# Masked attention over a graph: adjacency in whole row blocks, 14 of 24 tiles turned by the DMA crossbar, and V as the streamed operand

## What was changed

The adjacency ring goes from 4 slots of 3072 columns to 2 slots of 6144 columns, so each load carries one block of 128 rows whole; the first block comes in six pieces of 1024 columns with a semaphore each. Which tiles the crossbar turns goes from (2, 2) of four to (2, 2, 3) of four over the units of 1024 columns, that is 14 of a pair's 24 tiles in place of 12; the turned planes get a ring of 10 of their own (they shared 6 with the planes to be turned, which now have 7), and their products are 4 steps later. In multiply_tile the probabilities become the stationary operand: for each 128 columns and each block, one matmul streams V's high and low part side by side (256 columns) against the high probabilities, and one streams V's high part (128 columns) against the low ones. There were 6 matmuls of 256 columns for a tile; there are 4 of 256 and 4 of 128. The output now comes unturned, in two halves, so copy_out_t and turn_out are gone and finish makes four VectorE operations in place of two. The turned rows of the next pair go through ps_pt in place of ps_out.

```diff
-ADJ_RING = 4
-ADJ_UNITS = 3
+ADJ_RING = 2
+ADJ_UNITS = 6
 PT_RING = 4
-PLANE_RING = 6
+PLANE_RING = 7
+TURNED_RING = 10
 X_RING = 3
 X_BLOCKS = 8
-DMA_TILES = (2, 2)
+DMA_TILES = (2, 2, 3)
 PROB_SLOTS = 16
...
-    SPLIT_HI = {2: STEPS + 1, 3: STEPS + 3}
-    SPLIT_LO = {2: STEPS + 1, 3: STEPS + 3}
+    SPLIT_HI = {1: STEPS + 1, 2: STEPS + 1, 3: STEPS + 3}
+    SPLIT_LO = {1: STEPS + 1, 2: STEPS + 1, 3: STEPS + 3}
     SEND = STEPS + 1
     TURN = STEPS + 4
     PV_PE = TURN + 3
-    PV_DMA = STEPS + 11
-    COPY = PV_DMA + PER_UNIT * UNITS + 1
-    TURN_OUT = COPY + 2
-    FINISH = TURN_OUT + 1
+    PV_DMA = STEPS + 15
+    FINISH = PV_DMA + PER_UNIT * UNITS + 3
     Q_TURN = 18
     Q_SCALE = 19
...
-        return a >= PER_UNIT - DMA_TILES[u % 2]
+        return a >= PER_UNIT - DMA_TILES[u % len(DMA_TILES)]
...
+    rows_tile = {j: sum(STEPS * i + TURN + PER_UNIT * u + a < STEPS * (j - 1) + Q_TURN for i, u, a in pe_tiles)
+                 for j in range(1, PAIRS)}
+    rows_of_tile = {t: j for j, t in rows_tile.items()}
...
-        v_hi = sb("v_hi", [P, N], F16)
-        v_lo = sb("v_lo", [P, N], F16)
+        v_pair = sb("v_pair", [P, N // P, 2, P], F16)
         ut_hi = sb("ut_hi", [P, N], F16)
         ut_lo = sb("ut_lo", [P, N], F16)
 
         probs = sb("probs", [P, PROB_SLOTS, UNIT], F32)
         adj_in = sb("adj_in", [P, ADJ_RING, ADJ_UNITS, UNIT], I32)
         planes = sb("planes", [P, PLANE_RING, 2, CH_TILE, 2, P], F16)
-        planes_t = sb("planes_t", [P, PLANE_RING, 2, CH_TILE, 2 * P], F16)
+        planes_t = sb("planes_t", [P, TURNED_RING, 2, CH_TILE, 2 * P], F16)
...
-            return ps_scores[:, 1, :2 * P] if j == 0 else ps_out[:, (j + 1) % 2, 0, :]
+            return ps_scores[:, 1, :2 * P] if j == 0 else ps_tile(rows_tile[j])[:, :2 * P]
...
+            def load_first_adj(u):
+
+                sp.dma_start(adj_in[:, 0, u], blocks_of(adj)[0, 0, :, u * UNIT:(u + 1) * UNIT]
+                             ).then_inc(first_adj_loaded[u], 16)
...
-                block, first = k * ADJ_UNITS // UNITS, k * ADJ_UNITS % UNITS * UNIT
                 s = k % ADJ_RING
                 if k >= ADJ_RING:
                     sp.wait_ge(masked_done, ADJ_UNITS * (k - ADJ_RING + 1))
                 sp.dma_start(adj_in[:, s].rearrange("p t n -> p (t n)"),
-                             blocks_of(adj)[block // X_BLOCKS, block % X_BLOCKS, :, first:first + ADJ_UNITS * UNIT]
+                             blocks_of(adj)[k // X_BLOCKS, k % X_BLOCKS]
                              ).then_inc(adj_loaded[s], 16)
 
             def turn_planes(j, u, a):
                 d = dma_tile[j, u, a]
-                s = d % PLANE_RING
                 sp.wait_ge(plane_lo_done, d + 1)
-                if d >= PLANE_RING:
-                    sp.wait_ge(pv_done, place[dma_tiles[d - PLANE_RING]] + 1)
-                sp.dma_start_transpose(planes_t[:, s].rearrange("p h c (b m) -> p (h c b) m", m=P),
-                                       planes[:, s].rearrange("p h c b k -> p (h c b k)")
-                                       ).then_inc(planes_turned[s], 16)
+                if d >= TURNED_RING:
+                    sp.wait_ge(pv_done, place[dma_tiles[d - TURNED_RING]] + 1)
+                sp.dma_start_transpose(planes_t[:, d % TURNED_RING].rearrange("p h c (b m) -> p (h c b) m", m=P),
+                                       planes[:, d % PLANE_RING].rearrange("p h c b k -> p (h c b k)")
+                                       ).then_inc(planes_turned[d % TURNED_RING], 16)
...
-            for k in range(ADJ_RING):
-                load_adj(k)
+            for u in range(UNITS):
+                load_first_adj(u)
+            load_adj(1)
...
-                    pe.wait_ge(ut_lo_done, HALF)
-                if j >= 3:
-                    pe.wait_ge(out_ready, j - 2)
+                    pe.wait_ge(vt_copied, HALF)
+                if j >= 1 and rows_tile[j] >= 2:
+                    pe.wait_ge(pt_lo_done, rows_tile[j] - 1)
                 for b in range(2):
...
+                if t in rows_of_tile:
+                    pe.wait_ge(h_scaled, 2 * rows_of_tile[t] + 2)
...
-                    pe.wait_ge(planes_turned[d % PLANE_RING], 16 * (d // PLANE_RING + 1))
-                    s, high, low = d % PLANE_RING, planes_t[:, :, 0], planes_t[:, :, 1]
+                    pe.wait_ge(planes_turned[d % TURNED_RING], 16 * (d // TURNED_RING + 1))
+                    s, high, low = d % TURNED_RING, planes_t[:, :, 0], planes_t[:, :, 1]
                 else:
                     t = pe_tile[j, u, a]
                     pe.wait_ge(pt_lo_done, t + 1)
@@ -451,13 +468,15 @@
                     high, low = (x.rearrange("p s c b m -> p s c (b m)") for x in (pt_hi, pt_lo))
                 for c in range(CH_TILE):
                     ch = (PER_UNIT * u + a) * CH_TILE + c
-                    v = slice(ch * P, (ch + 1) * P)
-                    hi, lo = high[:, s, c, :], low[:, s, c, :]
-                    acc = ps_out[:, j % 2, 0, :]
-                    nc.tensor.matmul(acc, v_hi[:, v], hi, start=(p == first_of[j] and c == 0), stop=False)
-                    nc.tensor.matmul(acc, v_lo[:, v], hi, start=False, stop=False)
-                    last = nc.tensor.matmul(acc, v_hi[:, v], lo, start=False,
-                                            stop=(p == last_of[j] and c == CH_TILE - 1))
+                    for b in range(2):
+                        rows_of = slice(b * P, (b + 1) * P)
+                        acc = ps_out[:, j % 2, b, :]
+                        first = p == first_of[j] and c == 0 and b == 0
+                        final = p == last_of[j] and c == CH_TILE - 1 and b == 1
+                        nc.tensor.matmul(acc, high[:, s, c, rows_of], v_pair[:, ch].rearrange("p h d -> p (h d)"),
+                                         start=first, stop=False)
+                        last = nc.tensor.matmul(acc[:, :D], low[:, s, c, rows_of], v_pair[:, ch, 0, :],
+                                                start=False, stop=final)
...
-            def turn_out(j):
-                pe.wait_ge(out_t_copied, j + 1)
-                for b in range(2):
-                    last = nc.tensor.transpose(ps_out[:, j % 2, 1, b * P:(b + 1) * P], out_t[:, b * P:(b + 1) * P],
-                                               ident[:])
-                last.then_inc(out_turned, 1)
...
+                    for jj, u in at(G, PV_DMA + a, PER_UNIT, UNITS):
+                        if crosses(u, a):
+                            multiply_tile(jj, u, a)
                     for jj, u in at(G, PV_PE + a, PER_UNIT, UNITS):
                         if not crosses(u, a):
                             multiply_tile(jj, u, a)
-                    for jj, u in at(G, PV_DMA + a, PER_UNIT, UNITS):
-                        if crosses(u, a):
-                            multiply_tile(jj, u, a)
-                for jj, _ in at(G, TURN_OUT, 1, 1):
-                    turn_out(jj)
...
-                    act.wait_ge(planes_turned[s], 16 * (d // PLANE_RING))
+                    e = d - PLANE_RING
+                    act.wait_ge(planes_turned[e % TURNED_RING], 16 * (e // TURNED_RING + 1))
...
-            def copy_out_t(j):
-                act.wait_ge(pv_done, last_of[j] + 1)
-                if j >= 1:
-                    act.wait_ge(out_turned, j)
-                nc.scalar.activation(out_t[:], ps_out[:, j % 2, 0, :], ACT.Copy, scale=v_unscale[:, 0:1]
-                                     ).then_inc(out_t_copied, 1)
...
+                if k == 0:
+                    dve.wait_ge(first_adj_loaded[t], 16)
+                else:
+                    dve.wait_ge(adj_loaded[s], 16 * (k // ADJ_RING + s))
...
+                nc.vector.reciprocal(plain_inv[:, b:b + 1], row_sum[:, b:b + 1]).then_inc(inverse_ready, 1)
+                dve.wait_ge(inverse_ready, 2 * j + b + 1)
+                nc.vector.tensor_scalar(inv_sum[:, j % 2, b:b + 1], plain_inv[:, b:b + 1], v_unscale[:, 0:1], None,
+                                        ALU.mult).then_inc(inv_ready, 1)
 
             def finish(j):
-                dve.wait_ge(out_turned, j + 1)
+
+                dve.wait_ge(pv_done, last_of[j] + 1)
                 dve.wait_ge(inv_ready, 2 * j + 2)
                 if j >= 1:
                     dve.wait_ge(out_stored, 16 * j)
                 for b in range(2):
                     last = nc.vector.scalar_tensor_tensor(
-                        out=out_sb[:, b, :], in0=ps_out[:, j % 2, 1, b * P:(b + 1) * P],
-                        scalar=inv_sum[:, j % 2, b:b + 1], in1=x_pair(j)[:, b, :], op0=ALU.mult, op1=ALU.add)
+                        out=half_out[:, b, :], in0=ps_out[:, j % 2, b, D:], scalar=inv_sum[:, j % 2, b:b + 1],
+                        in1=x_pair(j)[:, b, :], op0=ALU.mult, op1=ALU.add)
+                last.then_inc(half_ready, 1)
+                dve.wait_ge(half_ready, j + 1)
+                for b in range(2):
```

(43 more changed lines are left out.)

## The computation

```python
x, adj = ...                     # x (6144, 128) float32, adj (6144, 6144) int32, about 0.26% ones
h = maximum(layernorm(x), 0)
scores = einsum('md,de,ne->mn', h, weight, input)      # weight (128, 128), input (6144, 128)
scores = where(adj > 0, scores, -2**32 + 1)
out = x + softmax(scores / 0.07, axis=1) @ input
```

## The kernel as it stood

| what | value |
|---|---|
| time, median of 3 runs | 948.72 us (947.9 to 948.79) |
| the profiled execution: its own time, its span | 947.57 us, 945.7 us |
| PE (TensorE matmul) busy | 913.4 us, 97% |
| PEld (TensorE weight load) busy | 663.1 us, 70% |
| DVE (VectorE) busy | 814.0 us, 86% |
| ACT (ScalarE) busy | 712.9 us, 75% |
| POOL (GpSimd) busy | 517.2 us, 55% |
| adjacency loads | 96 of 1536 KB, 7.3 us from issue to landing (median) |
| DMA transposes | 288, 6.5 us from issue to landing (median) |
| DMA over 18 to 28 us, when only adjacency is being loaded | 429 GB/s |
| longest wait of PE in all, on the mask-add of VectorE | 12.5 us, 10 times |
| transposes' issue queue waiting for GpSimd's low planes | 352.5 us, 197 times |

### One profiled run, no edit

The page is one execution under the profiler, slowest core; times in us unless marked ns, Lnnn a source line. Parts: engine busy times, 40 slices in busy tenths (PEclk is TensorE's granted clock), DMA queues, the critical chain, the costliest instruction groups (busy, mean ns, idle before and its releaser), DMA issues. The chain is left out here.

```text
span 945.7 us, 19245 instructions
## 1 busy us (share of the span) xinstructions
PE 913.4 (97%) x6507; PEld 663.1 (70%) x6507; DVE 814.0 (86%) x1523; ACT 712.9 (75%) x1544; POOL 517.2 (55%) x798
## 2 busy tenths in 40 slices
PE   4859999999999999999999999999999999999997
PEld 3326777777777777777777777777777777777776
DVE  4899889889988888898898988888888988998863
ACT  4457778777777877777877777877777877777786
POOL 1117656556566466565565565664665655656444
PEclk9999999999999999999999999999999999999999
DMA  9569999999999999999999999999999999999856
GB/s 309 193 229 234 262 264 250 251 251 247 278 264 253 267 267 280 256 264 267 263 285 274 275 252 266 268 249 279 269 260 269 243 277 242 276 252 272 160 102 114
DMA packets 328752, 237.24 MB, mean 251 GB/s; under 512 B 306256, under 2 KB 315600, under 8 KB 316368
## 3 DMA queue, kind: packets, MB, share of 16 engines
q1 hardware_dynamic: 328656, 236.04, 101.7%
HBM read 157.35 MB, written 3.15 MB: 170 GB/s over the span
## 5 line engine op out<-in xcount | busy, mean ns | idle before, releaser
L363 POOL TENSOR_TENSOR planes<-probs,planes 128x256 f16<-128x256 f32 x576 | 416.1, 744 | 362.1 <-ACT planes L545 362.1
L707 DVE CUSTOM_DVE_ANT_0 probs<-ps_scores,adj_in,s_unscale 128x1024 f32<-128x1024 f32 x288 | 368.4, 1279 | 18.5 <-issue 0.9
L553 ACT ACTIVATE probs<-probs,exp_bias 128x1024 f32<-128x1024 f32 x288 | 331.9, 1152 | 15.9 <-DVE exp_bias L721 15.9
L534 ACT CAST pt_hi<-ps_pt 128x512 f16<-128x512 f32 x288 | 167.9, 583 | 183.3 <-PE ps_pt L433 181.8
L727 DVE TENSOR_TENSOR pt_lo<-ps_pt,pt_hi 128x512 f16<-128x512 f32 x288 | 197.6, 686 | 86.3 <-ACT pt_hi L534 85.4
L417 PE MATMUL ps_scores<-ut_hi,h_hi 128*128 128x512 f16 x576 | 219.0, 380 | 17.4 <-DVE unit_max L707 12.5
L419 PE MATMUL ps_scores<-ut_hi,h_lo 128*128 128x512 f16 x576 | 219.0, 380 | 0.0
L418 PE MATMUL ps_scores<-ut_lo,h_hi 128*128 128x512 f16 x576 | 218.8, 380 | 0.0
L690 DVE TENSOR_SCALAR adj_in<-adj_in 128x1024 f32<-128x1024 int32 x288 | 216.2, 751 | 0.0
L545 ACT CAST planes<-probs 128x256 f16<-128x256 f32 x576 | 203.3, 404 | 0.1
L433 PEld LDWEIGHTS ps_pt<-ident,probs 128*128 128x128 f32 x1152 | 144.2, 141 | 53.4 <-issue 0.7
(11 more groups left out here) (67 smaller groups left out, 667.9 us busy)
## 6 DMA issues: line engine op xcount, KB each, us to landing
adj_in<-adj SPq DMA_DIRECT2D x96, 1536.0 KB, 7.3
planes_t<-planes SPq DMA_TRANSPOSE x288, 6.5
x_in<-x SPq DMA_DIRECT2D x6, 512.0 KB, 4.0
probs<-v SPq DMA_DIRECT2D x6, 512.0 KB, 6.7
y<-out_sb SPq DMA_DIRECT2D x24, 128.0 KB, 3.0
w_sb<-w SPq DMA_DIRECT2D x1, 64.0 KB, 3.5
```

What stands on the lines that cost most here:

```text
L363: last = nc.gpsimd.tensor_tensor(planes[:, s, 1, :, b, :], p, planes[:, s, 0, :, b, :], ALU.subtract)
L553: nc.scalar.activation(piece, piece, ACT.Exp, bias=exp_bias[:, b:b + 1], scale=1.0, accum_out=unit_sum[:, b, u:u + 1]).then_inc(exp_done[b ...
L707: nc.vector.tensor_tensor_reduce(out=probs[:, slot[j, b, u], :], in0=ps_scores[:, n % 2, :], in1=adj_in[:, n // ADJ_UNITS % ADJ_RING, n % ...
```

## On the chip

Run time went up by 2.1%.

The changed kernel takes 968.46 us (median of 4 runs, 966.42 to 972.54) against 948.75 us for the one before. The ratio is 1.0214, with a 95% interval of 1.0181 to 1.0247. It is slower by about 20 us; 930 us had been forecast. The profiled execution took 970.28 us, with a span of 968.5 us.

The account below looks back on a forecast made before the run. TensorE was taken as the bound: 948.7 us less 26 us (1.1 us a pair over 24 pairs) is 923, and a third of a possible 23 us for weight loads brings it to 930 us, range 917 to 960 us.

Parts of the forecast that it names:

- TensorE bounds the kernel before: Steady stretch: TensorE is busy 38.00 of 38.00 us at full clock, so its work per pair sets the time.
- It should just fit: DMA per pair: 14 transposes with the adjacency make 35.5 us against TensorE's 35.8 us, so DMA keeps up.
- The saving of two turned tiles: TensorE, each pair: two tiles fewer to turn, 0.88 us a pair, 21 us in all.
- The output's turns: TensorE, end of each pair: two turns of the output go, 0.22 us a pair, 5 us in all.
- products of equal cost: multiply_tile on TensorE: streamed columns stay equal, six of 256 against four of 256 and four of 128.
- The weight load: 128-column products on TensorE: up to 0.065 us of load unhidden, 0.01 us each, 23 us in all; a third likely.
- The rival named as the strongest: 128-column products: a float16 load blocks about 0.08 us, 58 us in all, giving 980 us; slower overall had chance 0.32.

## Looking back

### Why the prediction was wrong

**The main cause.** The kernel is slower because 14 transposes a pair and the adjacency together ask more of the DMA side, with all of them on one issue queue, than it delivers in the time of TensorE's work. By the page of the profile, the kernel moves 249.99 MB; less 3.1 MB of V and 1.4 MB of instructions that is 10.2 MB a pair. At the 36.2 us a pair that TensorE needs (the spacing of the output stores with half the adjacency left out) it would take about 283 GB/s. Over 300 to 700 us the changed kernel got 269 GB/s, and its pair lasts 38.1 us. That this is what costs is shown by three runs. With only half the adjacency loaded and every transpose kept, the kernel took 933.76 us. With 12 crossbar tiles in place of 14, it took 953.66 us. With 1536 KB loads in four slots and 12 slots for the planes (half of V was left out of SBUF to make room, and its products read the other half twice), so that neither VectorE waited for adjacency nor ScalarE for a plane slot, it took 988.01 us, and TensorE waited for turned tiles instead.

The issue queue shows the same limit most directly. Over 300 to 700 us it stood for 1.0 us in gaps in the changed kernel, with planes that were ready 6.9 us (median) before their transpose was issued. It stood for 78.8 us with 12 crossbar tiles, for 92.5 us with half the adjacency, and for 1.0 to 1.1 us in three kernels with 14 tiles, the whole adjacency and other ring lengths, of 968.37 to 990.25 us. Issuing alone does not fill it: a pair has 14 transposes of at least 1.23 us and a few loads of 0.57 us, some 19 us of 38. The rest is time in which an issue takes longer, up to 9.7 us, as behind a load that has not landed.

**TensorE bounds the kernel before.** Right, but it was not the only engine near its end. The kernel before moved 267 GB/s at a DMA share of 108.6% (the time of all packets added up, over the time of 16 engines). Two kernels that do wait for DMA, with 14 crossbar tiles and the same 1536 KB loads on one queue, stand at 108.7% and 109.3% with 260 and 264 GB/s. Its issue queue stood in gaps for only 21.5 us of the 400 from 300 us on. So the kernel before already had little DMA time to spare, and the trace said so. It was not used in the forecast. The waits view hides it: it gives 352.5 us of waiting for low planes to the issue queue, but all gaps of that queue in the whole run come to 140 us.

**"It should just fit": the step that failed.** The forecast added 15 transposes that took 63.7% of 35 us, 1.5 us each, to adjacency at 429 GB/s, 14.7 us a pair, and got 35.5 us for a pair against TensorE's 35.8. Both prices were read where the other transfer was absent, in the drain and at the start. Together they need more. The changed kernel's pair takes 38.1 us and, with 1536 KB loads, 39.2 us. The same sum for 12 transposes gives 32.6 us, which would leave 4.2 us without work for DMA in each pair of 36.8 us of the kernel before; its DMA share was 1.09 over 300 to 700 us, and the gaps of its issue queue come to 2.0 us a pair. That comparison could have been made beforehand. The Trainium skill puts the fabric's ceiling at 435 GB/s (page "DMA: Bandwidth & Descriptors", section "Where 436 GB/s comes from"). This case agrees within 3% where plain loads run alone: 423 to 445 GB/s over 18 to 28 us in the kernel before, the changed one and those of the experiments. The mix with transposes never came near it on one queue: 260 to 271 GB/s.

**The saving of two turned tiles, 21 us.** Right in size where DMA leaves it free: 933.76 us with half the adjacency against 953.04 us with 12 tiles is 19 us. In the kernel as changed none of it arrives; the change is 15 us slower than the same kernel with 12 tiles (953.66 us).

**The output's turns, 5 us, and products of equal cost.** With 12 crossbar tiles and four adjacency slots put back, which leaves the streamed V, the kernel took 953.04 us: 4.9 us slower (ratio 1.0048, interval 1.0033 to 1.0063) where 5 us of gain had been counted. The products cost 0.660 us a tile in place of 0.655. The two turns of the output, 0.22 us a pair, did go. The first turn after the scores waits a little, 0.235 us in place of 0.216. That turn now shares ps_pt with the turned rows of the next pair, which ScalarE has to fetch first; that this is its reason is read from the program and from a small wait for ScalarE in the changed kernel (4.6 us, 19 times), and was not tried apart.

**The weight load, up to 23 us, of which 7 were taken as likely.** It costs nothing of the kind. A 128-column product gives way after 0.056 us on average (552 of them over 216 us, beside 559 of 256 columns at 0.109 us, in the kernel with 12 crossbar tiles). The Trainium skill gives two figures for products of 128 columns, about 81 ns each in a sustained stream with weight loads and about 56 ns for the isolated gap (page "TensorE: Matmul & The Clock Gate", section "Back-to-back issue gap"). Here, where such products alternate with ones of 256 columns, the trace stands with the shorter figure, and the measurement decides. The rival named as the strongest, a blocking weight load with 980 us, therefore named the right direction with the wrong mechanism: that the measured time lies on its side of 948 us is luck.

**Whole-block loads.** They had been given no price. With 14 tiles they are worth about 20 us: with 12 plane slots in both, the kernel took 968.37 us with whole blocks and 988.01 us with four slots of 3072 columns; with 7 plane slots it is 968.46 against 990.25 us, the latter at a lower granted clock (0.979). With 12 tiles they change nothing (953.66 and 953.04 us), as TensorE sets the pace there.

**What stays open.** The limit is not the bytes alone. With the loads issued by ScalarE, on a second queue, the same transfers ran at 279 GB/s in the mean for 114 us with TensorE full, where the best 114 us of the changed kernel have 274; but they stalled before and after, and that execution took 1113.34 us in all. On one queue this mix got 260 to 271 GB/s over 400 us. Whether the DMA engines, packet size, the transposes' own handling or the order in which one queue holds transposes behind a load sets it was not separated. Sending the loads five steps earlier in the same queue is no test of it: there the queue stood still for masks (1041.46 us).

### What to carry to other kernels

Price a DMA transpose next to the loads it will run beside, not in a drain where it runs alone. Before moving work to a DMA queue, look for gaps in that queue's own timeline and for data that is ready before its transfer is issued: the kernel before had gaps of 21.5 us in 400, and with two more transposes a pair they were gone, at 15 us more than with the two turns left to TensorE. A wait that a view gives to the queue is not yet a gap. When a wait disappears and the time stays, look for the next place where the same shortage shows: here it stood at the adjacency, the plane ring or the turned tiles, whichever ring was short, and it went only with two transposes a pair or half the adjacency taken away.

### What the runs showed of the hardware

- Loads of 24 KB a row in place of 12 KB lowered the DMA share from 109.4% to 100.8% at the same 263 GB/s, with 12 transposes a pair.
- A saturated queue did not show as transposes that land late. The changed kernel's transposes landed 3.7 us (median) after their issue against 6.5 us before; the delay stood ahead of the issue, where finished planes waited 6.9 us (median, 300 to 700 us) against 1.4. From planes ready to landing it is 13.2 against 8.2 us. The longest landing grew to 13.1 us.
- The issue of a DMA transpose held the queue for 1.23 us at least, a plain load for 0.57 us in the median. Behind a 3072 KB load two transposes took 4.7 and 5.0 us to issue, until the load landed.
- Two queues, one with transposes and one with loads, carried 279 GB/s for 114 us in one execution and stalled at other times, with the slowest transpose at 29.3 us in one kernel and 54.0 us in the other.
- The granted clock fell where TensorE had single long pauses: the mean is 0.979 with four slots and 14 tiles, where its longest wait for ScalarE was 4.3 us, against 0.996 in the kernel before. With 12 plane slots as well it was 0.997, though TensorE was idle for as much time (376.5 us of 400 busy, against 379.0), in waits of up to 1.8 us for turned tiles.
